# Two 64x128 mask products of the attention scores become four 64x64 products

### What does this kernel compute?

```python
S = jnp.einsum('bnid,bnjd->bnij', ql, kl)                                     # finest level
S = jnp.where(jnp.triu(jnp.ones((BLOCK, BLOCK), bool), 1), neg_max, S)
S = S - S.max(-1, keepdims=True)
A = jnp.exp(S)
y = jnp.einsum('bnij,bnjd->bnid', A, vl)
Av = A.sum(-1)
...
S = jnp.einsum('bnid,bnjd->bnij', q2, k1b)                                    # coarser levels
...
out = Ysum / (Asum + EPS)[..., None]
```

### Which lines change?

Each mask product is split along TensorE's columns: instead of one product with 128 columns of weights, two with 64 columns, each writing its own 64 partitions of the PSUM bank. The streamed columns of each stay 512 or 256. Nothing else changes.

```diff
                 for head in range(2):
                     rows = slice(head * D_B, head * D_B + D_B)
                     mask = mask_bf[rows, rough * 64:rough * 64 + 64].unsqueeze(1).to_broadcast([D_B, count, 64])
-                    pe.matmul(S[head][:, 0:64 * count], pair_bf[rows, :], mask, start=True, stop=False)
+                    for r in range(2):
+                        half = slice(64 * r, 64 * r + 64)
+                        pe.matmul(S[head][half, 0:64 * count], pair_bf[rows, half], mask, start=True, stop=False)
```

### Where does the old version spend its time?

How to read it: one execution, slowest core, us unless ns; L and a number is a source line. 1 busy time by engine, 2 the same in 40 slices (tenths; PEclk the granted TensorE clock), 3 DMA queues, 4 the chain that set the end, 5 groups by cost and what they waited for, 6 DMA issues and landing times.

```text
span 559.1 us, 16575 instructions
## 1 busy us (share of the span) xinstructions
PE 506.0 (91%) x6408; PEld 307.2 (55%) x6408; DVE 425.8 (76%) x979; ACT 291.5 (52%) x624; POOL 250.6 (45%) x294
## 2 busy tenths in 40 slices
PE   6989888888989998999999999999999967989991
PEld 3323232356544544777767777777777755644540
DVE  3396958988747766878899888899878988847762
ACT  3644254254458864666545555546644523448870
POOL 3556677655524454252244443233333335533542
PEclk9999899998999998999999999999999987899997
DMA  6899820000269962100000000000000000169964
GB/s 182 319 426 270 94 25 0 2 0 20 66 194 277 273 211 67 31 3 21 21 21 22 22 21 22 22 21 22 22 20 9 7 2 9 40 184 277 277 215 137
DMA packets 45325, 54.09 MB, mean 97 GB/s; under 512 B 10880, under 2 KB 36416, under 8 KB 44224
## 3 DMA queue, kind: packets, MB, share of 16 engines
q1 hardware_dynamic: 42688, 47.78, 29.6%
q0 software_dynamic: 2560, 5.26, 2.7%
HBM read 43.55 MB, written 9.48 MB: 95 GB/s over the span
## 4 chain that ended last, share of the span: by engine, by line
PE 63%; DVE 22%; issue 6%; DMA 3%; ACT 3%; POOL 2%; SPq 0%; DVEq 0%; POOLq 0%; ACTq 0%
PE psum L1249 9%; PE psum L1748 7%; PE psum L1730 7%; PE psum L1821 5%; PE psum L1800 5%; PE psum L1268 4%; PE psum L1769 3%; PE psum L1256 3%; DVE arena L761 3%; POOL sorted_x L1467 2%; DVE arena L755 2%; PE psum L277 2%; PE psum L278 2%; PE psum L1007 1%; DVE arena L2030 1%
## 5 line engine op out<-in xcount | busy, mean ns | idle before, releaser
L2200 POOL TENSOR_TENSOR arena<-arena 128x512 f32<-128x512 f32 x32 | 40.9, 1302 | 110.6 <-issue 103.9
L1495 POOL DMA_INDIRECT y_tok<-arena,to x48 | 46.6, 971 | 63.3 <-ACT arena L1318 62.1
L1916 ACT ACTIVATE arena<-psum 128x512 f32<-128x512 f32 x64 | 38.1, 597 | 47.4 <-PE psum L1730 44.4
L1730 PE MATMUL psum<-arena 128*128 128x512 f32 x128 | 59.2, 605 | 0.7 <-ACT arena L1899 0.7
L1249 PE MATMUL psum<-experts,arena 128*32 x96 | 50.2, 604 | 1.1 <-ACT arena L1308 1.1
L1249 PE MATMUL psum<-arena 128*32 128x512 f32 x288 | 50.9, 605 | 0.0
L661 POOL TENSOR_TENSOR arena<-arena 128x512 f32<-128x512 f32 x32 | 37.2, 1179 | 27.9 <-DVE arena L761 17.5
L1748 PE MATMUL psum<-arena 128*128 128x128 f32 x384 | 47.5, 278 | 0.8 <-ACT arena L1921 0.8
L1748 PEld LDWEIGHTS psum<-arena 128*128 128x128 f32 x384 | 45.2, 192 | 1.8 <-ACT arena L1921 1.8
L2137 POOL TENSOR_TENSOR arena<-arena 128x256 f32<-128x256 f32 (+4 forms) x75 | 33.6, 447 | 25.9 <-ACT arena L1935 18.9
L1730 PEld LDWEIGHTS psum<-arena 128*128 128x128 f32 x128 | 22.9, 189 | 35.4 <-issue 33.8
(11 more groups left out here) (240 smaller groups left out, 1195.2 us busy)
## 6 DMA issues: line engine op xcount, KB each, us to landing
arena<-in_experts SPq DMA_DIRECT2D x48, 384.0 KB, 4.4
experts<-in_experts SPq DMA_DIRECT2D x8, 1536.0 KB, 17.3
arena<-sorted_x SPq DMA_DIRECT2D x48, 64.5 KB, 3.7
sorted_x<-zeros SPq DMA_DIRECT2D x2, 1536.0 KB, 14.3
arena<-in_w_qkv SPq DMA_DIRECT2D x16, 192.0 KB, 2.8
arena<-y_tok SPq DMA_DIRECT2D x8, 256.0 KB, 3.1
x_tok<-in_x SPq DMA_DIRECT2D x4, 256.0 KB, 4.6
arena<-in_w_out SPq DMA_DIRECT2D x16, 64.0 KB, 1.9
```

Source lines behind the costliest of these rows:

```text
L1495: pool.indirect_dma_start(out=y_tok, out_offset=bass.IndirectOffsetOnAxis(ap=f_to[:, s:s + 1], axis=0), in_=f_gy[(s + 4) % 8], in_offset=N ...
L1730: pe.matmul(ring("in", n, j)[:, :], b_w[n % 2][:, which * P:which * P + P], x, start=True, stop=True)\
L1916: act.activation((b_q, b_k)[which][:, part * CHUNK:part * CHUNK + CHUNK], src, ACT.Copy, scale=(D_B ** -0.5, 1.0)[which]).then_inc(h["drai ...
L2200: pool.tensor_tensor(b_yn[:, part], b_y[:, part], b_rec[:, part], ALU.mult).then_inc(h["normed"], 1)
```

### How fast was the old version?

| | before |
|---|---|
| time, median of 3 runs | 561.95 us (559.59 to 561.98) |
| span of the profiled execution | 559.1 us |
| TensorE busy in the span | 506.0 us, 91% |
| VectorE busy in the span | 425.8 us, 76% |
| chain that ended last, by engine | PE 63%, DVE 22%, issue 6%, DMA 3% |
| block attention, 205 to 445 us: busy PE, DVE, ACT, POOL | 233.2, 203.2, 128.4, 90.0 us of 240.0 |
| one unit, 297.7 to 312.0 us: busy PE, DVE, ACT, POOL | 14.30, 12.21, 7.35, 7.18 us of 14.30 |
| granted TensorE clock, 205 to 445 us | 0.99 |
| mask products (line 1763) | 64 matmuls: 32 of 512 columns, 32 of 256 |

### What was expected?

TensorE was taken to bound the block attention. Fine and rough calls save 3.5 to 4.8 us, added instructions cost at most 1.1 us, some three quarters reach the end: about 3 us, giving 558.9 us (555.5 to 562.5).

### Did it help?

Run time went down by 0.52%.

The changed kernel took 557.79 us (median of 14 runs, 556.97 to 561.51), the kernel before 560.68 us beside it (median of 14 runs, 557.84 to 562.95). The ratio is 0.9948, with a 95% interval of 0.9933 to 0.9963: faster by 2.9 us, or half a per cent.

The account below looks back on a forecast made before the run.

Parts of the forecast that it names:

- TensorE sets the pace save in some units: In the block attention, mask time saved on TensorE is paid by the kernel's end, save where VectorE holds the chain.
- the empty time lies at the change of shape: Around the masks, the array empties where tile shape changes; 0.10 us of each call is not streaming.
- The saving per call: At the block attention's masks: 0.15 to 0.20 us per fine call, 0.07 to 0.10 us per rough one, sixteen each.
- the added instructions: Two more products and loads per mask call, costing at most 1.1 us in all, partly hidden under the streaming.
- The share that reaches the end: Of the saving at the block attention's masks, some three quarters should reach the kernel's end: about 3 us.
- The main way to a slower kernel: Mask halves stream in turn: 0.21 or 0.11 us more per call, 5 us in all, about 567 us; slower 0.11.

### Why was the prediction right?

The main cause is the change of tile shape on TensorE. The kernel works through sixteen units, each a pair of heads, with masked scores at the finest level (fine) and at the coarser levels together (rough). Mask products in 64x128 tiles between products in 64x64 tiles start only when the products before them are all but through, and the next scores start only when the masks are: before, the first fine score started 0.32 us behind the masks; with masks in 64x64 tiles it starts 0.02 us behind the last of them, and a unit that TensorE holds falls from 14.21 to 13.81 us. Masks cut into 64x32 tiles, a shape that again differs from the neighbours', gave all of it back (14.24 us a unit, 562.65 us in all beside 560.65), and one extra product of just 16 columns in a 64x128 tile cost 0.21 us a unit, where the same product in a 64x64 tile cost nothing. The Trainium skill says as much on the page TensorEngine Tiling (Array Packing), under Key Properties: changing the tiling mode drains TensorE. The runs here agree: two changes around the extra product cost 0.21 us, the two around a fine mask 0.25 us and the one more at a rough mask 0.15 us, so 0.10 to 0.15 us for each change.

The forecast was about 3 us less than the 561.95 us on record, 558.9 us; measured were 557.79 us beside 560.68, 2.9 us less. Point by point:

- That TensorE sets the pace save in some units, and that time saved there is paid out, held for a little over half of them: eight of the fifteen stretches from the projections of one unit to those of the next became 0.39 to 0.42 us shorter.
- That the empty time lies at the change of shape, and not in the masks' streaming, held. The split masks of the rough scores hold the chain that ends last no shorter (0.23 us for 0.21); the scores behind them do (0.46 for 0.62).
- The saving per call (the masks of one set of scores) was put too low: 0.15 to 0.20 us for a fine call and 0.07 to 0.10 us for a rough one, less up to 1.1 us in all for the added instructions. Measured, with those instructions in it, it is 0.25 and 0.15 us, so 6.4 us over sixteen units instead of 3.5 to 4.8. The instructions were nearly free: eight mask products instead of two held the chain for 0.34 us instead of 0.32 in the kernel with 64x32 tiles.
- The share that reaches the end was put too high: three quarters were expected, and 2.9 of 6.4 us arrived, under a half. The rest went to units in which VectorE, and GpSimd behind it, end last. Two of them even came out longer (15.24 to 15.77 and 14.71 to 14.96 us), as TensorE stood waiting there. With VectorE's row maxima left out of both kernels, these two shrank to the others' length and the same split was worth 6.2 us (555.29 to 549.12), of which the traces show 5.0 us between the projections at full clock. How much of it GpSimd alone held back stays open.
- The two errors nearly cancel: the mechanism was right, but that the sum came out so close is luck.
- The main way to a slower kernel, that the two halves of a head's mask stream one after the other, did not happen: four rough mask products take 0.23 us together, where two took 0.21.

### What carries over to other kernels?

On TensorE look at which tile shapes stand next to each other, before looking at how full the tiles are: a product of another shape between many small ones costs the emptying of the array on both sides, however little it streams (16 columns cost 0.21 us here). A sign of it in a trace is weight loads of the next group that start only as the last product ends, with an idle time that no engine explains (0.23 us ahead of the fine scores of the kernel before). And a saving per unit is multiplied only by the units that the engine holds: count those in which another engine is already close, since there the gain turns into a wait.

### What did the runs show of the hardware?

Products in the same tile shape but in different tiles do not keep the order of the program among each other. The changed kernel's first fine mask product starts at 308.47 us, ahead of five products of the weights with the values that stand before it in the program and start from 308.48 us on, and the first sums of the weights start at 309.67 us, with two scores that stand before them only at 309.73 us and later. I read this as each quarter of the array running its own work ahead, so that uneven ends of one group are filled by the next. This differs from the page TensorE: Matmul & The Clock Gate of the Trainium skill, which under The mechanism has products start and end strictly in program order; by the starts recorded here that does not hold across tiles (the ends in these records are modelled and decide nothing). Before, the change of shape also took this overlap away: in the kernel with 64x32 masks the groups stand one after the other again, and the first fine mask starts at 310.57 us, behind the last weighting product at 310.43.

It was not expected either that six mask products more would be so cheap: eight fine mask products of 512 columns in 64x32 tiles held the chain for 0.34 us, two in 64x128 tiles for 0.32.
